# Image 1's softmax maxima by copies into an operand row, with a new order of products in attention

## The diff under test

Row 127 of the operands, unused before, is 1 in k_aug. In image 1 the negated maxima of each head are copied by DMA into row 127 of q_aug, so that the transposed scores come with the maximum already subtracted, and the bias product is left out for image 1. Even heads are issued by SyncE, odd heads by GpSimd, once VectorE has the maximum. The scores of image 1 take every second query per matmul, so that the copy's order is that of the tokens. Between the layers a copy of a row of zeros clears the maxima rows. SyncE issues the loads of the convolution's weights behind its six copies of layer 0. The order of the products is written out; VectorE's normalisations, but the first, stand behind all maxima, GpSimd's multiplications behind its copies, and ScalarE copies attention out one pair later. At the end of layer 0 the output's bias product ("biases") stands in front of the first tokens product ("early").

```diff
+MAX_ROW, ZERO_ROW = AUG - 1, AUG - 9
+ORDER = """s0 s1 s2 T0 T1 s3 s4 b0 b1 s5 b2 s6 b3 s7 T2 s8 b4 s9 b5 s10 T3 s11 b6 b7 V0 s12 T4 s13 b8 s14 b9 s15 T5 s16 b10 s17 b11
+           s18 s19 s20 V1 s21 s22 s23 T6 T7 V2 T8 r0 T9 V3 T10 p0 T11 V4 p1 V5 r1"""
...
-    heads = G * NH
-    steps = [("scores", 0, 0), ("scores", 0, 1), ("scoresT", 0, 0), ("scores", 0, 2)]
-    for n in range(G * PAIRS):
-        i, p = divmod(n, PAIRS)
-        for m in range(2):
-            steps += [("bias", i, 2 * p + m)]
-            if 2 * n + 3 + m < heads:
-                steps += [("scores", *divmod(2 * n + 3 + m, NH))]
-        if n < G * PAIRS - 1:
-            steps += [("scoresT", *divmod(n + 1, PAIRS))]
-        else:
-            steps += [("project", 0, 0), ("project", 0, 1)] if layer else [("sum", 0, 0), ("sum", 1, 0), ("project", 0, 0)]
-        if n >= 2 and n % 2 == 0:
-            steps += [("values", *divmod(n // 2 - 1, QUADS))]
-    steps += [("values", 1, 2)]
+    names = {"s": ("scores", NH), "T": ("scoresT", PAIRS), "b": ("bias", NH), "V": ("values", QUADS), "p": ("project", QUADS), "r": ("sum", 1)}
+    steps = []
+    for step in ORDER.split():
+        product, per_image = names[step[0]]
+        if product != "sum" or layer == 0:
+            steps += [(product, *divmod(int(step[1:]), per_image))]
     if layer == 0:
-        steps += [("project", 0, 1), ("project", 0, 2), ("project", 1, 0), ("mean", 0, 0), ("project", 1, 1), ("var", 0, 0),
-                  ("project", 1, 2), ("early", 0, 0), ("early", 1, 0), ("mean", 1, 0), ("early", 0, 1), ("var", 1, 0),
-                  ("early", 1, 1), ("biases", 0, 0)]
+        steps += [("project", 0, 2), ("project", 1, 0), ("mean", 0, 0), ("project", 1, 1), ("var", 0, 0),
+                  ("project", 1, 2), ("biases", 0, 0), ("early", 0, 0), ("mean", 1, 0), ("early", 1, 0), ("var", 1, 0),
+                  ("early", 0, 1), ("early", 1, 1)]
...
+        def row_of_max(eng, layer, n, landed):
+
+            a_wait_done(eng, ("scores", layer, 1, n))
+            eng.dma_start(q_aug[MAX_ROW:MAX_ROW + 1, n // 2, 1, n % 2].bitcast(F32), neg_max[:, 1, n].bitcast(F32)
+                          ).then_inc(landed, 16)
...
+            def load_max(layer, p):
+
+                row_of_max(sp, layer, 2 * p, max_loaded[p])
+
             sp.wait_ge(aug_loaded[1], 16 * MOVES)
+            for p in range(PAIRS):
+                load_max(0, p)
             for dst, src in conv_loads:
                 sp.dma_start(dst, src).then_inc(conv_loaded, 16)
...
+            b_wait_done(sp, ("scoresT", 0, G - 1, PAIRS - 1))
+            sp.dma_start(q_aug[MAX_ROW:MAX_ROW + 1, :, 1].bitcast(F32), q_aug[ZERO_ROW:ZERO_ROW + 1, :, 1].bitcast(F32)
+                         ).then_inc(max_rows_cleared, 16)
             sp.wait_ge(q_high_ready, 3)
             take_wait()
-            b_wait_done(sp, ("scoresT", 0, G - 1, PAIRS - 1))
...
             load_rel(1, 1, 1)
+            for p in range(PAIRS):
+                load_max(1, p)
...
-                    ins = mm(tile_a(use)[0:HALF, z * T:(z + 1) * T], q_aug[:, n // 2, i, n % 2, z * HALF:(z + 1) * HALF],
+                    ins = mm(tile_a(use)[0:HALF, z * T:(z + 1) * T], q_aug[:, n // 2, i, n % 2, z:T:2] if i else q_aug[:, n // 2, i, n % 2, z * HALF:(z + 1) * HALF],
...
                 b_wait_free(pe, use)
+                if i:
+                    pe.wait_ge(max_loaded[p], 16 * (layer + 1))
+                    pe.wait_ge(max_pooled[layer][p], 16)
                 for m in range(2):
                     for z in range(2):
-                        mm(tile_b(use)[0:HALF, m, z * T:(z + 1) * T], k_aug[:, p, i, m, z * HALF:(z + 1) * HALF],
-                           q_aug[:, p, i, m, :], start=(z == 0), stop=False, skip_group_check=True)
+                        ins = mm(tile_b(use)[0:HALF, m, z * T:(z + 1) * T], k_aug[:, p, i, m, z * HALF:(z + 1) * HALF],
+                                 q_aug[:, p, i, m, :], start=(z == 0), stop=(i == 1 and z == 1), skip_group_check=True)
+                if i:
+                    ins.then_inc(b_full_of(use), 1)
...
                     maxima(layer, *divmod(n, PAIRS))
-                    if n >= 4 and n % 2 == 0:
-                        normalise(layer, *divmod(n // 2 - 2, QUADS))
-                normalise(layer, 1, 1)
-                normalise(layer, 1, 2)
+                    if n == G * PAIRS - 2:
+                        normalise(layer, 0, 0)
+                for quad in range(1, G * QUADS):
+                    normalise(layer, *divmod(quad, QUADS))
...
-                    if n >= 2 and n % 2 == 0:
+                    if n >= 3 and n % 2:
                         take_attn(layer, *divmod(n // 2 - 1, QUADS))
...
             def attention(layer):
+                for p in range(PAIRS):
+                    row_of_max(pool, layer, 2 * p + 1, max_pooled[layer][p])
...
+    key_rows[MAX_ROW] = 1
```

More of the change, by code:

```diff
@@ L267, in build @@
         dve_step, passed = sem("dve_step"), sem("passed")
+        max_loaded = [sem(f"max_loaded{p}") for p in range(PAIRS)]
+        max_pooled = [[sem(f"max_pooled{layer}_{p}") for p in range(PAIRS)] for layer in range(LAYERS)]
+        max_rows_cleared = sem("max_rows_cleared")
         def tile_c(quad):
@@ L522, in scores @@
                     pe.wait_ge(aug_loaded[1], 16 * MOVES * (layer + 1))
+                    if layer:
+                        pe.wait_ge(max_rows_cleared, 16)
                 if i == 0 and n == 0 and layer:
```

## The computation

```python
attn = jnp.einsum('bqd,bkd->bqk', q * scale, k)
rel_h = jnp.einsum('bhwc,hkc->bhwk', r_q, Rh)
rel_w = jnp.einsum('bhwc,wkc->bhwk', r_q, Rw)
attn = (attn.reshape(b * nh, h, w, h, w) + rel_h[:, :, :, :, None] + rel_w[:, :, :, None, :]).reshape(b * nh, h * w, h * w)
attn = jax.nn.softmax(attn, axis=-1)
out = jnp.einsum('bqk,bkd->bqd', attn, v)
...
x = x + _L0_conv_ref(_gn(x), ...)
x = x + _L1_conv_ref(_gn(x), ...)
```

## The kernel as it stood

| what | value |
|---|---|
| time, median of 3 | 111.47 us (111.38 to 112.14) |
| the profiled execution, its own time | 111.66 us |
| its span, slowest core (4) | 109.5 us |
| spans of the 8 cores | 107.8 to 109.5 us |
| granted TensorE clock of the cores | 0.996 to 1.0 |
| PE busy | 100.8 us (92%) |
| DVE busy | 71.5 us (65%) |
| ACT busy | 55.9 us (51%) |
| POOL busy | 23.5 us (21%) |
| chain that ended last | PE 61%, DVE 11%, ACT 7%, SPq 7%, issue 6%, DMA 4% |

### One profiled run, no edit

How to read it: one execution, slowest core, us unless ns; L and a number is a source line. 1 busy time by engine, 2 the same in 40 slices (tenths; PEclk the granted TensorE clock), 3 DMA queues, 4 the chain that set the end, 5 groups by cost and what they waited for, 6 DMA issues and landing times.

```text
span 109.5 us, 2416 instructions; the slowest of 8 cores (107.8 to 109.5 us)
## 1 busy us (share of the span) xinstructions
PE 100.8 (92%) x936; PEld 85.3 (78%) x938; DVE 71.5 (65%) x193; ACT 55.9 (51%) x100; POOL 23.5 (21%) x34
## 2 busy tenths in 40 slices
PE   5998999969999999997999999999979979999980
PEld 2574499959898888776989997998969868888760
DVE  5878924678878998275250569088909685998480
ACT  7238485752675656223323066879634764657400
POOL 8990090000010222220000000305080720222200
PEclk9999999999999999999999999999999999999999
DMA  2797025658628988000000000053586510000003
GB/s 45 189 219 214 7 78 147 180 176 233 168 72 242 239 270 259 29 3 0 0 0 6 0 0 0 13 155 99 164 238 181 153 54 0 3 6 0 0 0 110
DMA packets 6950, 10.82 MB, mean 99 GB/s; under 512 B 843, under 2 KB 6109, under 8 KB 6940
## 3 DMA queue, kind: packets, MB, share of 16 engines
q1 hardware_dynamic: 6940, 10.68, 35.0%
HBM read 4.66 MB, written 0.30 MB: 45 GB/s over the span
## 4 chain that ended last, share of the span: by engine, by line
PE 61%; DVE 11%; ACT 7%; SPq 7%; issue 6%; DMA 4%; POOL 1%; DVEq 0%
PE bank_b L548 7%; SPq L398 7%; PE bank_c L569 7%; PE bank_b L537 6%; PE bank_b L512 5%; PE bank_b L475 4%; PE bank_a L526 4%; DMA q_aug<-rel 4%; PE bank_b L704 3%; PE bank_a L590 3%; PE bank_a L704 3%; PE bank_b L725 3%; ACT ln_sq L1154 2%; PE bank_c L526 2%; PE bank_a L580 2%
## 5 line engine op out<-in xcount | busy, mean ns | idle before, releaser
L1090 ACT ACTIVATE probs<-bank_b 98x784 f32<-98x784 f32 x24 | 19.8, 825 | 10.6 <-PE bank_b L548 10.6
L892 DVE TENSOR_REDUCE neg_max<-bank_a 98x2 fp32r<-98x392 f32 x32 | 16.9, 550 | 3.7 <-PE bank_a L526 3.6
L548 PE MATMUL bank_b<-ident_r,neg_max 98*98 98x196 f32 x96 | 17.5, 267 | 0.0
L1257 POOL TENSOR_TENSOR attn<-attn,sums 128x196 f32<-128x196 f32 x11 | 6.7, 606 | 41.2 <-DVE sums L910 41.2
L548 PEld LDWEIGHTS bank_b<-ident_r,neg_max 98*98 98x98 f32 x96 | 12.0, 164 | 3.5 <-issue 2.8
L537 PE MATMUL bank_b<-q_aug,k_aug 128*98 128x196 f32 x96 | 12.7, 255 | 0.0
L526 PE MATMUL bank_a<-k_aug,q_aug 128*98 128x196 f32 x64 | 11.0, 256 | 0.6 <-issue 0.6
L892 DVE TENSOR_REDUCE neg_max<-bank_c 98x2 fp32r<-98x392 f32 x16 | 8.8, 552 | 4.2 <-PE bank_c L526 4.1
L569 PE MATMUL bank_c<-probs,v_aug 128*32 128x196 f32 x192 | 10.5, 335 | 0.0
L537 PEld LDWEIGHTS bank_b<-q_aug,k_aug 128*98 128x98 f32 x96 | 10.5, 163 | 0.0
L512 PE MATMUL bank_b<-full,rel_w 128*84 128x56 f32 x112 | 10.0, 257 | 0.0
(11 more groups left out here) (130 smaller groups left out, 181.0 us busy)
## 6 DMA issues: line engine op xcount, KB each, us to landing
conv_w<-in_conv_w SPq DMA_DIRECT2D x3, 771.8 KB
q_aug<-rel SPq DMA_DIRECT2D x16, 128.6 KB
q_aug<-high SPq DMA_DIRECT2D x8, 147.0 KB
k_aug<-high SPq DMA_DIRECT2D x8, 147.0 KB
q_aug<-low SPq DMA_DIRECT2D x4, 147.0 KB
k_aug<-low SPq DMA_DIRECT2D x4, 147.0 KB
w_qkv<-in_w_qkv SPq DMA_DIRECT2D x1, 432.0 KB
w_o_all<-in_w_o SPq DMA_DIRECT2D x1, 384.0 KB
```

The source lines that it names most:

```text
L548: ins = mm(dst[:, :, z * HALF:(z + 1) * HALF], neg_max[:, i, n, z:z + 1].to_broadcast([HALF, HALF]), ident_r[:].unsqueeze(1).to_broadcast( ...
L892: v.tensor_reduce(neg_max[:, i, 2 * p + m], tile_a(use)[0:HALF, 0:2 * T].rearrange("p (z t) -> p z t", z=2), AX_X, ALU.max, negate=True).t ...
L1090: s.activation(probs[0:HALF, pair % PROBS].rearrange("p m z t -> p m (z t)"), tile_b(use)[0:HALF, :, 0:2 * T], ACT.Exp).then_inc(b_done_of ...
L1257: v.tensor_tensor(attn[:, i, q, 0:T], attn[:, i, q, 0:T], sums[:, q, 0:T], ALU.mult).then_inc(attn_ready, 1)
```

## Forecast, written ahead of the run

First VectorE, then ScalarE was to set attention's pace, no longer TensorE. Gains of 2.3 us (layer 0), 0.6 (output's bias product) and 1.2 (layer 1) make 4.1, about 3.1 after late copies: 108.4 us, range 106.9 to 110.9.

## Timing with the edit

The kernel now needs 2.4% less time.

The kernel takes 108.88 us (median of 4, 108.59 to 109.18) against 111.42 us before (median of 4): a ratio of 0.9757, 95% interval 0.9722 to 0.9791, so 2.4% or about 2.5 us faster. The profiled execution took 109.18 us, its slowest core (5) had a span of 107.4 us, and the cores lie between 105.2 and 107.4 us at a granted clock of 0.996 to 1.0.

What follows compares the result with a forecast made beforehand.

Steps and rivals of the forecast that it cites:

- The bias product of the output, put ahead of the first tokens product, fills a wait: End of layer 0: the product fills TensorE's wait of 0.65 us at 50.73, 0.6 us won.
- Layer 1: 1.2 us: Attention of layer 1: from operands landing at 89.66 to the last copy, 12.6 us instead of 13.85, 1.2 us won.
- the forecast's 12.6: Layer 1, from image 1's operands landing to the last copy out of bank_c: 5.6 + 6.0 + 1.0 us.
- The forecast's 5.6 us to the first exponential: Layer 1, first part of the count from the landing of image 1's operands, ahead of 6.0 and 1.0 us.
- Layer 0: 2.3 us: Attention of layer 0: the last copy out of bank_c starts near 44.0 instead of 46.33, 2.3 us won.
- Deduction for the copies' latency: Both layers: copies take 2 to 3 us to land, so the last can be late by half a microsecond in each.
- The forecast's way to a slower kernel: Small copies cost over 2 us of a queue each, six on GpSimd end 5 us late: 113 us; slower over 1%: 0.08.

## Looking back

### Why the prediction was right in total and wrong in layer 0

The forecast was 108.4 us with a range of 106.9 to 110.9; measured were 108.88 us, 2.5 us less than the 111.42 us before. The main cause of the gain is the work that left TensorE: 48 bias matmuls, 2.2 us a layer. In the new order, which moves the transposed scores of image 1 behind the last scores, they would all stand in that tail, where TensorE and ScalarE set the end. With these products put back into the new order and the copies taken out, the kernel took 113.12 us against 111.85 us for the kernel before in the same runs, a ratio of 1.0127 where the change has 0.9757, and from the first maximum of layer 0 to the store it was 3.67 us longer than the changed kernel. The order leaves time for the copies' latency, but with the products kept in it, it cost 1.2 us from first maximum to store against the kernel before (81.38 against 80.18), although the new place of the output's bias product saved 0.67 of that. The missing products more than pay for it. What the copies would bring in the old order, no run shows.

Term by term, with means over the eight cores:

- *The bias product of the output, put ahead of the first tokens product, fills a wait: 0.6 us.* Right. The stretch from the statistics to the convolution's first sums fell from 13.74 to 13.07 us, and with that product put back behind the tokens it was 13.74 us again.
- *Layer 1: 1.2 us.* Right in size (1.35 us, from 20.55 to 19.20), wrong in its reason. I took the start of image 1 from the landing of its operands at 89.66 us in the profiled core, held it fixed, and looked for the gain behind it. That core was the odd one out: its last operand loads were issued by 87.74 us, those of the seven others by 85.68 to 86.56 us. On those seven TensorE did not wait for the rows: head 12 is image 1's first, its maximum stood 8.1 us behind the layer's first, and the bias products and transposed scores of image 0 stood ahead of its scores. Now it stands at 6.7 us, and the 1.4 us that the layer won lie in that earlier start. With the products back in the new order it stood at 6.7 us too, but the last copy came 14.5 us behind it. Now that takes 12.54 us, and before the change it took 12.3 us on six of the eight cores, so behind head 12's maximum nothing was won. Nor does the 12.54 us bear out the forecast's 12.6, which counts from the landing: on the profiled core head 12's maximum started 0.6 us behind it, so the like figure now is about 13.1. The forecast's 5.6 us to the first exponential is not the count of layer 0 either, which gives 0.5 + 9 x 0.55 + 0.4, about 5.9; the exponentials took 5.5 us instead of 6.0, and the end 1.64 us instead of 1.0.
- *Layer 0: 2.3 us.* This is the term that was mis-sized: it measured 0.42 us (21.23 to 20.81). The forecast let TensorE go as no longer setting the pace, and much of what is missing stands on TensorE. Three things ate the term. First, the forecast let VectorE run through its 24 maxima at 0.55 us each, with nothing between the images. In fact the maxima start 0.47 us apart, but then VectorE stands 1.4 us between head 11, image 0's last, and head 12: for 0.7 us TensorE has a values product in front of those scores, and for another 0.7 us it waits for image 1's operand rows. Without four of these row loads the changed kernel's layer 0 was 0.78 us shorter, the kernel before only 0.12 us: a load that was just in time became a wait. The values product could not be got rid of so simply: with it two heads later, VectorE lost the same 0.7 us between heads 12 and 20. The faster pace and the gap nearly cancel, so head 20's maximum ended about where it was forecast, but the first exponential of image 1 came 0.7 us later than forecast, since heads 21 to 23, behind a second values product, and the first transposed pair still stood between. Second, the exponentials took 6.5 us instead of 6.0: the last copy of maxima lands up to 3.4 us after its issue, beside the convolution's loads, and with these loads put behind the copies the layer was 0.54 us shorter. The forecast had this half microsecond as a deduction of its own. Third, from the end of the last exponential to the last copy out of bank_c it took 1.65 us, not 1.0. On core 7 the last exponential ends at 43.18 us and the last values product (L592) starts at 43.90, behind a projection of an earlier quad (L644) that TensorE has had since 43.06, without a gap (timelines of ScalarE and TensorE):

```profile
42.36 0.82 ACT L1113 ACTIVATE probs<-bank_b 98x784 f32<-98x784 f32 x1 [0.20 <-PE bank_b L558]
43.20 0.34 ACT L1105 ACTIVATE attn<-bank_c 128x196 f32<-128x196 f32 x1
44.84 0.33 ACT L1105 ACTIVATE attn<-bank_c 128x196 f32<-128x196 f32 x1 [1.31 <-PE bank_c L592]
...
43.06 0.90 PE L644 MATMUL bank_a<-attn,w_o_all 128*96 128x196 f32 x4
43.90 0.88 PE L592 MATMUL bank_c<-probs,v_aug 128*32 128x196 f32 x16
```

  The values product also needs ScalarE's copy of the quad before it, which now stands behind the last exponential, but that copy ended at 43.54, 0.36 us before the product started.

  Together 0.7 + 0.5 + 0.65 = 1.85 us of the 2.3, which leaves 0.45. The row wait and the late copies were taken away by runs; the third is read from the timelines only. With the row loads, the late copies and the place of the values product all changed at once, layer 0 took 19.44 us.
- *Deduction for the copies' latency: half a microsecond in each layer.* Right in layer 0 (0.54 us), too much in layer 1, where the convolution's loads do not run beside them and the six exponentials of image 1 take 4.64 us from the first one's start to the last one's, with gaps of 0.2 us at most.

So, with the deduction taken off, layer 0 was forecast at 1.8 us and gave 0.42, and layer 1 was forecast at 0.7 us and gave 1.35. That the sum came out 0.5 us from the measured time is in that part luck: one term was too large, the other too small. The forecast's way to a slower kernel, 113 us, was that each small copy costs over 2 us of a queue. It did not come: one occupied GpSimd for 0.56 us and SyncE's queue for 0.76 us, at a pace of about one a microsecond on each, so no backlog arose.

The Trainium skill bears on the latency: "DMA: Bandwidth & Descriptors", section "Anatomy of one DMA — SWDGE (gpsimd) path", gives a DMA issued from GpSimd a fixed cost of about 2 us, most of it until the write is confirmed. With that the trace agrees: 1.8 us in the median from issue to landing. Its section "Queues, rings and completion order" says that each DMA engine serves the queues it has work for in turn, a packet at a time. The late landings beside the convolution's loads (up to 3.4 us, and at most 2.1 us once these loads were moved) fit it; the packets' turns themselves were not looked at.

### What to carry to other kernels

When work leaves the engine that sets the pace, ask first what it was just in time for: a load that the slower order hid becomes the next wait, and an in-order queue may hold a product of another stage in front of the one that is now urgent. A copy of under a kilobyte took 1.8 us to land here, which a reordering can hide; but look for bulk loads that are issued just before its reader needs it, as beside them one took up to 3.4 us. And count stretches on all cores, not on the slowest alone: here the core that the page of the kernel before showed had a wait in layer 1 that seven others did not have.

### What the runs showed of the hardware

- The same 98 pairs of 8 bytes kept SyncE's queue busy for 0.758 us and GpSimd for 0.560 us per issue, in the median of twelve each. View of the tile neg_max in the kernel after, core 5 (durations min/median/max in ns):

```profile
L379 SPq DMA_DIRECT2D q_aug<-neg_max x12: 757/758/787, 33.6 to 95.7; - x12
L379 POOL DMA_DIRECT2D q_aug<-neg_max x12: 559/560/721, 34.4 to 96.5; - x12
...
DMA to landing us min/median/max: 1.8/1.8/3.4
```

- Back to back, VectorE's maxima of 98x392 start 0.47 us apart although each is recorded with 0.55 us, and two exponentials of 98x784 that follow each other take 1.54 us although one takes 0.82: a mean from the page, multiplied by a count, overstates a gapless run, by 16% for the maxima (0.553 against 0.475 us).
- Loading TensorE's weights from every second query of q_aug (stride 2) costs nothing that shows: the group of weight loads for the scores in bank_a, half of which now have this stride, is recorded with a mean of 166 ns, against 165 ns before.
